# The last batch's attention ahead of older batches' routing, and a mixture-of-experts loop written out pair by pair

## The edit

In steps 7 to 9 the order changes on four engines. TensorE forms the context of batch 7 ahead of the logits of batch 5, and puts `ranks` of batch 5 between the two halves of the projection and `ranks` of batch 6 ahead of the logits of batch 7. DVE has these steps written out (`last_steps`). ACT makes the second norm of batch 7 right behind that of batch 6. GpSimd sends four of the eight scatters of batch 4 in step 6 and the other four in step 7, behind the group norm of batch 7; batch 6 gets row and slot tiles of its own (`h2_mid`, `slot_last0`). The low chunks are spread otherwise. In the expert stage all eight experts are written out with constant numbers, the table holds one packed word per pair, and all four words are loaded at the start. In a tail block ACT and DVE deal with the second half of the hidden values before the next block's rows.

```diff
-SPLIT = 6
+SPLIT = 4
@@ experts
-    def pair(e, last):
-        v = [eng.value_load(tab[0:1, bass.ds(e + half, 1)], min_val=0, max_val=128 * 128 * 64 - 1) for half in range(2)]
-        for half in range(2):
-            expert(e + half, half, not (last and half), *blocks_of(v[half]))
-
-    with eng.Fori(0, E // 2 - 1) as m:
-        pair(m * 2, False)
-    pair(E - 2, True)
+    v = [eng.value_load(tab[0:1, m:m + 1], min_val=0, max_val=32 * 32 * 4096 - 1) for m in range(E // 2)]
+    for m in range(E // 2):
+        full, tails = v[m] >> 17, (v[m] >> 12) & 31
+        again, tail, g0, t0 = blocks(v[m], full, tails)
+        expert(2 * m, 0, True, again, tail, g0, t0)
+        expert(2 * m + 1, 1, m < E // 2 - 1, *blocks(v[m] >> 6, full + again + 1, tails + tail))
@@ TensorE, step
-                if old:
-                    hold(pe, h2T_r, (i - 1) * 2)
...
+                if old and not (cur and not nxt):
+                    logits()
                 if cur:
...
                         pe.matmul(ps[2 + h][:, :], bd[:, h, :], qT[:, h, :], start=True, stop=True).then_inc(c_ps, 1)
+                if old and cur and not nxt:
+                    logits()
...
                     project(0)
+                    if old and not nxt:
+                        ranks()
                     project(1)
@@ ScalarE, step
                 if last and i == B - 1:
-                    wait(act, scat, 16 + (i - 2) * 128)
-                    second_norm(i - 1, q)
+                    second_norm(B - 2, q)
                     high_chunks((1, 2))
+                    second_norm(B - 1, 1 - q)
@@ ScalarE, tail block
+                    high_half(1, NF)
                     turned(g + 1)
-                    high_half(1, NF)
@@ VectorE, steps 7 to 9
+            def last_steps():
+                context_stats(B - 1)
+                keep_averages(B - 1)
+                layer_stats(B - 2, 0, ln2_l, B + 1, bn2)
+                keep_logits(B - 3)
+                two_best(B - 3)
+                routing(B - 3)
+                routed(B - 3, 1)
+                residual(B - 1)
+                layer_stats(B - 1, 0, ln2_l, B + 2, bn2)
+                shift_rows(B - 2, 1, scale_rows(B - 2, 1))
+                low_chunk(0)
+                shift_rows(B - 1, 0, scale_rows(B - 1, 0))
+                keep_logits(B - 2)
+                two_best(B - 2)
+                routing(B - 2)
+                low_chunk(1)
+                routed(B - 2, 0)
+                for n in range(2, 5):
+                    low_chunk(n)
+                keep_logits(B - 1)
+                two_best(B - 1)
+                routing(B - 1)
+                low_chunk(5)
+                routed(B - 1, 1)
...
+            steps(dve, step, -1, B - 2, 2, B - 3)
+            last_steps()
@@ VectorE, tail block
                     mult(1, NF, 5)
+                    low_half(1)
                     turned(g + 1)
-                    low_half(1)
@@ GpSimd, step
+                if isinstance(i, int) and i == B - 2:
+                    scatter(i - 2, q, 0, SPLIT)
+                elif isinstance(i, int) and i == B - 1:
                     roots(i - 1, None, i + 3)
-                    pool.wait_ge(scat, 16 + (i - 2) * 128)
-                    scatter(i - 2, q, 0, SPLIT)
+                    scatter(i - 3, 1 - q, SPLIT)
                     roots(i, None, i + 4)
-                    scatter(i - 2, q, SPLIT)
+                    scatter(i - 2, q)
```

More of the change, by code:

```diff
@@ L273, in adaln_moe_kernel @@
         ident = c("ident")
-        h2_last = kv[:, :, :].rearrange("p a b -> p (a b)")[:, 0:NJ * RW].rearrange("p (a b) -> p a b", a=NJ)
+        h2_last = [t.rearrange("p a b -> p (a b)")[:, 0:NJ * RW].rearrange("p (a b) -> p a b", a=NJ)
+                   for t in (h2_mid[:, :, :], kv[:, :, :])]
         def routed_rows(b, q):
-            return h2_last if isinstance(b, int) and b == B - 1 else h2[q]
+            return h2_last[b - (B - 2)] if isinstance(b, int) and b >= B - 2 else h2[q]
         def xb(b, off=0, n=NJ * D):
@@ L513, in step @@
                     averages()
-                if old and not nxt:
+                if not cur and not prv and old:
                     ranks()
@@ L554, in step @@
                         mm.then_inc(t2_ps, 1)
+                if prv and not cur:
+                    ranks()
             steps(pe, step, -1, B + 1, 2, B - 3)
@@ L732, in step @@
                     first_norm(i + 2)
[L733 to L736, removed]
                 if last and i == B - 1:
                     high_chunks((0,))
-                if last and i == B:
-                    high_chunks((3, 4))
+                if old and last and i != B:
+                    exponents(i - 2)
                 if last and i == B + 1:
@@ L784, in refill @@
                 def refill(n):
-                    if not isinstance(e, int):
+                    if e + 2 < E:
                         hold(act, wp_l, (e + 1) * NCH + n + 1)
@@ L1020, in step @@
                     context_stats(i)
-                if last and cur:
-                    keep_averages(i)
                 if old:
                     two_best(i - 2)
-                if cur and nxt:
+                if cur:
                     keep_averages(i)
@@ L1051, in step @@
-                if last and i == B:
-                    for n in range(1, 6):
-                        low_chunk(n)
-                if cur:
-                    for n in range(2):
-                        dve.wait_ge(o_ps, i * 2 + n + 1)
-                        dve.tensor_tensor(xb(i, n * 2 * D, 2 * D), ps[2 + n][:, :], xb(i, n * 2 * D, 2 * D), ALU.add)\
-                           .then_inc(x1_r, 1)
-                    hold(dve, x1_r, i * 2 + 2)
-            steps(dve, step, -1, B + 1, 2, B - 3)
+                for j in range(NJ):
+                    keep_kv(i + 1, j)
@@ new lines, in step @@
+                if prv:
+                    h = scale_rows(i - 1, q)
+                dve.wait_ge(ktv_ps, i + 2)
+                dve.tensor_tensor(bd[:, :, :].rearrange("p a b -> p (a b)"), ps[6][:, 0:KH * P], c("mask"), ALU.mult)\
+                   .then_inc(bd_r, 1)
+                if prv:
+                    shift_rows(i - 1, q, h)
+                if old:
+                    routed(i - 2, q)
+                if cur:
+                    residual(i)
+            def last_steps():
[23 more added lines that the diff above has]
+                routed(B - 1, 1)
```

79 lines of the change are left out of this document (38 added, 41 removed).

## What the kernel has to compute

```python
h = _layernorm(x) * (1 + ca) + sa
a = jnp.einsum('bthd,bshd->bhts', q, k)            # 32 heads of 8 channels
ctx = jnp.einsum('bhts,bshd->bthd', a, v)
mean = g.mean(axis=(2, 3), keepdims=True)          # g: ctx, per batch and head
gh = (g - mean) * rsqrt(var + EPS) * gn_w + gn_b
x = x + ga * (gh @ out_w.T + out_b)
h = _layernorm(x) * (1 + cb) + sb
logits = h @ gate_w.T                              # 8 experts
routing_weights, selected = phi_routing(logits)    # the best two, with their weights
for e in range(E):
    out += wte[:, e:e + 1] * ((silu(h @ w1[e].T) * (h @ w3[e].T)) @ w2[e].T)
x = x + gb * out
```

## Baseline

| | |
|---|---|
| median of 3 runs | 827.87 us |
| profiled execution | 827.57 us, span 825.9 us |
| mean granted TensorE clock | 0.974 of full |
| TensorE busy | 769.6 us, 93% |
| DVE busy | 457.6 us, 55% |
| ACT busy | 323.6 us, 39% |
| GpSimd busy | 305.4 us, 37% |

### One profiled run, no edit

How to read it: one execution, slowest core, us unless ns; L and a number is a source line. 1 busy time by engine, 2 the same in 40 slices (tenths; PEclk the granted TensorE clock), 3 DMA queues, 4 the chain that set the end, 5 groups by cost and what they waited for, 6 DMA issues and landing times.

```text
span 825.9 us, 13823 instructions
## 1 busy us (share of the span) xinstructions
PE 769.6 (93%) x4424; PEld 658.7 (80%) x4425; DVE 457.6 (55%) x1101; ACT 323.6 (39%) x530; POOL 305.4 (37%) x319
## 2 busy tenths in 40 slices
PE   5999999966499999999999999899999999999995
PEld 4778878845488889887988889788989879897985
DVE  4768888878565446434643743464365446434351
ACT  3454455525163344414442632363253334423240
POOL 2222666655725053243325043404325052343323
PEclk9999999986599999999999999999999999999998
DMA  9501222233857147152713453355237132232212
GB/s 357 187 23 46 98 97 97 98 123 112 278 137 195 30 71 179 34 109 51 204 33 68 128 107 72 70 148 108 45 72 204 35 49 40 38 59 53 46 32 24
DMA packets 44649, 81.80 MB, mean 99 GB/s; under 512 B 5778, under 2 KB 28634, under 8 KB 44354
## 3 DMA queue, kind: packets, MB, share of 16 engines
q0 software_dynamic: 16576, 26.30, 16.6%
q1 hardware_dynamic: 21124, 36.20, 13.2%
q10 hardware_dynamic: 6912, 18.88, 7.7%
HBM read 55.64 MB, written 26.10 MB: 99 GB/s over the span
## 4 chain that ended last, share of the span: by engine, by line
PE 78%; DVE 7%; issue 5%; POOL 4%; ACT 2%; DMA 1%; DVEq 0%; ACTq 0%; SPq 0%; POOLq 0%
PE ps L580 44%; PE ps L592 21%; PE ps L489 3%; POOL xg L1211 2%; PE ps L564 2%; PE ps L616 2%; PE ps L539 1%; DVE st L848 1%; PE ps L479 1%; DMA rows<-xg 1%; PE ps L531 1%; POOL rs L1193 1%; PE ps L463 1%; DVE h L1041 1%; PE ps L631 1%
## 5 line engine op out<-in xcount | busy, mean ns | idle before, releaser
L1270 POOL DMA_INDIRECT out<-ysb,rowid x67 | 106.2, 1585 | 331.7 <-DVE ysb L1136 295.1
L580 PE MATMUL ps<-xhi,whi 128*128 128x512 f32 x512 | 161.9, 397 | 6.7 <-issue 6.7
L795 ACT ACTIVATE sg<-ps 128x512 f32<-128x512 f32 x128 | 76.5, 598 | 224.7 <-PE ps L580 224.7
L580 PE MATMUL ps<-xhi,wlo 128*128 128x512 f32 x512 | 161.6, 397 | 0.0
L580 PE MATMUL ps<-xlo,whi 128*128 128x512 f32 x512 | 161.0, 395 | 0.0
L1119 DVE TENSOR_TENSOR hf<-ps,sg 128x512 f32<-128x512 f32 x128 | 88.6, 692 | 128.9 <-ACT sg L795 128.9
L592 PE MATMUL ps<-whi,hhi 128*128 128x256 f32 x512 | 144.7, 283 | 0.0
L592 PE MATMUL ps<-wlo,hhi 128*128 128x256 f32 x512 | 143.7, 281 | 0.0
L592 PE MATMUL ps<-whi,hlo 128*128 128x256 f32 x512 | 143.5, 280 | 0.0
L1108 DVE TENSOR_TENSOR hlo<-hf,hhi 128x512 fp32r<-128x512 f32 x128 | 88.6, 692 | 69.8 <-ACT hhi L774 69.8
L580 PEld LDWEIGHTS ps<-xhi,whi 128*128 128x128 f32 x512 | 95.4, 189 | 29.3 <-issue 7.6
(11 more groups left out here) (184 smaller groups left out, 899.5 us busy)
## 6 DMA issues: line engine op xcount, KB each, us to landing
raw<-we ACTq DMA_DIRECT2D x48, 384.0 KB, 4.2
rows<-xg SPq DMA_DIRECT2D x20, 512.0 KB, 3.9
raw<-we SPq DMA_DIRECT2D x16, 384.0 KB, 5.8
xg<-padt SPq DMA_DIRECT2D x8, 532.0 KB, 5.6
out<-X SPq DMA_DIRECT2D x8, 512.0 KB
modb<-modscr SPq DMA_DIRECT2D x8, 384.0 KB, 3.9
X<-x SPq DMA_DIRECT2D x1, 2560.0 KB, 17.9
X<-x SPq DMA_DIRECT2D x3, 512.0 KB, 11.3
```

What stands on the lines that cost most here:

```text
L580: mm = pe.matmul(ps[f % 2 * 2 + n_][:, :], a[:, at:at + P], b_[:, k, :], start=(k == 0 and a is hi and b_ is xhi), stop=(k == KH - 1 and b ...
L795: act.activation(sg[:, f % 2, :], ps[f % 2 * 2][:, :], ACT.Silu).then_inc(sg_r, 1)
L1270: pool.indirect_dma_start(out, bass.IndirectOffsetOnAxis(ap=rowid[:, t:t + 1], axis=0), ysb[:, t, :], None, bounds_check=B * S - 1, oob_is ...
```

## Expected

TensorE was taken to bound the experts, and a chain of waits the crossing into them. Crossing +2.6, pair borders -4.6 and tail blocks -2.7 sum to -4.7 on 827.57: 822.9, stated as 823.0, range 819.2 to 827.0.

## Timing with the edit

Change in run time: -0.41%.

The changed kernel took 824.41 us (median of 5, 824.18 to 826.60), the kernel before on the same chip 828.26 us (median of 5, 827.46 to 829.20). The ratio is 0.9959, 95% interval 0.9946 to 0.9972: faster by 0.28 to 0.54%. Forecast were 823.0 in a range of 819.2 to 827.0. The profiled execution took 824.40, its span is 822.7, against 827.57 and 825.9: 3.2 us less. The executions of one kernel fall into two groups about 1.2 us apart that go with the mean granted clock (the kernel before, over all its executions timed beside the experiments: 827.14 to 828.17 at 0.972 and more, 828.27 to 829.62 at 0.971 and less), and the profiled ones of both kernels, at 0.974 and 0.969, are of the quicker group of each, so that the spans differ by 3.2 where the medians differ by 3.85.

A forecast was written before the change was run, and what follows sets the result against it.

The forecast's parts named there:

- a crossing that loses: Between attention and experts: first expert matmul at 223.5 instead of 220.86, +2.6 us, bounds -0.4 to +7.
- Group norm 4.2 earlier: Last batch in the crossing: group norm starts at 176.5 instead of 180.74, projections at 180.0 instead of 184.2.
- Normalised rows at 194.8: Batch 7: layer statistics at 190.75 plus an unchanged 4.0 for roots and norm; rows 4.3 earlier than 199.1.
- Last routing at 210.8: Routing of batch 7 ends at 210.8 against 210.93 before, so the last batch's gain is spent: about 0.
- Rows landed at 218.3: First expert's rows: asked for at 213.5 behind low chunk 5, load takes 4.8, landed at 218.3 instead of 215.99.
- Loads +0.9, first one slow: TensorE's sequencer at the experts' start: four register loads instead of two cost 0.9 more, only the first slow.
- Pair borders -4.6: Expert stage: three issue gaps go, 3.85, and blocks behind them shorten, 0.8; sum 4.6, bounds 3.5 and 4.7.
- Tail blocks 3 x 0.9: Three tail blocks: TensorE's wait for hlo shrinks by 0.9 each, 2.7 in all, bounds 2.0 and 3.3.
- A: Rival: the crossing does not lose, last routing near 209, experts start near 220.5, 819.9 us; chance 0.14.
- B: Rival: pair borders keep their gaps, as loads were only 0.6 of 1.35; 827.5 us, no change; chance 0.10.
- C: Rival: code run for the first time stalls all seven expert borders, 832.9 us; 0.09 including a crossing losing over 8.

The follow-up runs named there:

- e8_chunks_in_gaps: e5_loads_split with ScalarE's high halves made earlier and the low chunks put into DVE's waits, only chunk 5 left between the last two routings; 822.34 us.
- e5_loads_split: e4_rows_early with one register word loaded ahead of expert 0 and the other three between experts 0 and 1; 822.95 us.
- e1_crossing: The kernel before with only the new order of steps 7 to 9 (SPLIT, low chunks), experts still looped, old tail block; 832.07 us.
- e7_low5_late: The kernel before with only low chunk 5 moved behind the last routing; 830.66 us against 828.11.
- e2_experts: The kernel before with only the written-out experts, packed table words and four register loads at the start; 825.70 us.
- e4_rows_early: The changed kernel with the first expert's rows asked for after low chunk 1 instead of after low chunk 5; 823.01 us.
- e10_after_warm: The changed kernel with idle matmuls, their result unread, put where TensorE waits in the crossing; 820.58 us.
- e12_all: The changed kernel with first rows asked for after low chunk 1, register words loaded one at a time, and idle matmuls in the crossing; 821.31 us.

## Review

### Why the prediction was right, and where its steps were not

The forecast lay 1.4 below the time measured. The two big terms, a crossing that loses and pair borders that gain, came as forecast; that the crossing came out within 0.3 is partly luck, as two misses in it cancelled. By its own steps:

- **Group norm 4.2 earlier.** gT at 179.71 for 180.0: right. Layer statistics of batch 7 at 189.99 for 190.75: a little earlier still.
- **Normalised rows at 194.8.** This step missed: 195.77. I gave roots and norm the 4.0 they took before. DVE's timeline and GpSimd's, first in the changed kernel, show what was different:

```profile
189.90 1.22 DVE L1009 TENSOR_TENSOR h_mid<-h_mid,modb 128x1024 f32<-128x1024 f32 x1
191.15 1.23 DVE L1014 TENSOR_TENSOR h_mid<-h_mid,modb 128x1024 f32<-128x1024 f32 x1
192.30 0.95 DVE L992 TENSOR_TENSOR wlo<-raw,whi 128x768 fp32r<-128x768 f32 x1
...
190.29 0.92 POOL L1220 TENSOR_SCALAR ve<-mv 128x4 f32<-128x4 f32 x1 [3.21 <-DVE nm L859]
191.39 1.89 POOL L1222 TENSOR_TENSOR rs<-ve,C 128x4 f32<-128x4 f32 x1 [0.18 <-POOL ve L1220]
```

  and the same two operations before, beside DVE's small routing operations (194.67 to 197.56):

```profile
195.09 0.25 POOL L1191 TENSOR_SCALAR ve<-mv 128x4 f32<-128x4 f32 x1
195.53 1.08 POOL L1193 TENSOR_TENSOR rs<-ve,C 128x4 f32<-128x4 f32 x1 [0.18 <-POOL ve L1191]
```

  The two took 2.81 instead of 1.33, and each ends just behind the end of a long DVE operation of two inputs (191.21 after 191.12; 193.28 after 193.25). The longer operations go with the new order in every profile: 0.92 and 1.89 in all seven kernels with the new order, 0.23 to 0.26 and 1.04 to 1.10 in all seven with the old one. In e8_chunks_in_gaps, where three low chunks and not one stand there on DVE, GpSimd's third operation (nm) takes 0.72 too, where it takes 0.20 in e5_loads_split. No run changed those DVE operations alone, so the rows point at them as the cause but do not isolate it. The Trainium skill (SBUF — State Buffer, Terms) says that DVE and GpSimd arbitrate for one pair of ports, locked for a whole instruction, and that the loser waits fully; these ends agree with it.
- **Last routing at 210.8.** 211.47 (211.29 + 0.18), 0.7 late, inherited from the step above. That the gain is spent before the last routing held.
- **Rows landed at 218.3.** Missed: asked for at 213.74 (13.5 expected), they took 6.01, not 4.8, and landed at 219.75. I had argued that fewer low chunks ahead of the load would shorten it; but the DMA engines were full meanwhile, as the last but one column of its windows shows, and e1_crossing and e7_low5_late had 6.33 and 7.08:

```profile
216.00:218.00 2.00, 0.00 (x0) 0.00 (x0) 1.76 (x9) 0.00 (x0) 1.68 (x2) 0.50 0.89 273
218.00:220.00 2.00, 0.12 (x1) 0.15 (x2) 1.24 (x2) 0.00 (x0) 1.70 (x2) 0.50 1.13 353
```

- **Loads +0.9, first one slow.** Missed the other way. TensorE's four loads start from 219.9 to 222.1, the first 0.15 behind the landing and not 0.6, and none took over 0.572; with the rows so late the way over ScalarE's own load (0.65) and its copy, which I had called shorter, is the one in the chain, up to 223.02, with 0.71 of "issue" behind it. The two misses cancelled, which is luck: 223.73 for 223.5, crossing +2.87 for +2.6. e2_experts and e4_rows_early show what four loads cost where the rows do not cover them: 1.6 to 2.0.
- **Pair borders -4.6.** Right: no gap, 3.85, and blocks of 22.41 instead of 22.66, together 4.6. That a block is slower behind a gap holds in the runs too: in all fourteen profiles the 96 matmuls take 22.66 to 22.68 behind a gap and 22.39 to 22.45 elsewhere, the first block apart.
- **Tail blocks 3 x 0.9.** The term was too large: 0.72, 0.71 and 0.75 together 2.2 (from the end of the block ahead to the end of a tail block's last matmul, in the chain, 11.60, 11.61 and 11.70 before, and 10.88, 10.90 and 10.95 now). From the end of the transposes (372.11) to TensorE's start (373.64) it is 1.53, where I had put 1.38. The wait is 0.48, not 0.3.
- **The first block.** It was in no term, though the earlier trace rows showed its start at the low clock. It took 24.72 for 23.93, +0.8, as more of it ran at the low clock. With the tail blocks' 0.5 and the crossing's 0.3 this makes 1.6, the difference of 1.5 between 822.9 and the profiled 824.40 but for rounding.

Of the rivals: A (the crossing does not lose) was wrong as its last routing was 211.5, not 209. e10_after_warm comes nearest to its condition: with idle matmuls the last routing is at 209.04 and the whole 3.8 faster, but the clock was still low from 199 to 209, and the first expert matmul is at 222.01, not 220.5, as the rows, asked for at 211.30, took 6.20 and not 3.9. B (borders keep gaps) is excluded by the chain. C (code that is run for the first time stalls) too. The queues that fetch instructions carried more (packets, MB); first before, then now:

```profile
q8 instruction: 15, 0.25, 0.1%
q14 instruction: 22, 0.18, 0.1%
```

```profile
q8 instruction: 24, 0.39, 0.2%
q14 instruction: 33, 0.27, 0.1%
```

These are 57 packets where there were 37, and no border has a piece of the chain for it. The rule cited with C (Runtime: NRT & Kernel Launch, Instruction fetch mechanics, in the Trainium skill), that a taken branch outside the fetched window stalls, would have had experts without a tail block stall at their jump, if it leads out of the window. The border at 663.28 shows 0.0, so such a stall was not seen here. What the border cost before fits the loads and their arithmetic: e5_loads_split brings a gap of 1.61 back in straight code by three loads alone.

### What to carry to other kernels

When a step is moved, look for the transfer that waits for its release: here one low chunk of 0.9 us, moved behind a routing, cost 2.6 us, because a row load hung on it through SyncE's queue. Judge the parts of a change in the order in which their waits end, and not by their sum: a late transfer hid the cost of four register loads, and it came out as soon as the transfer was early. And price the low clock of a crossing separately, with its share in the first block behind: here idle matmuls against it took off as much as the whole change (3.8 us).

### What the runs showed of the hardware that was not expected

- TensorE's sequencer was only 1.5 us ahead of the array at a border, though matmuls stood in a row; a register load of 0.3 with its arithmetic cost 0.24 to 0.45 there, three cost 1.61, and the 96 matmuls behind any such gap took 0.26 more than others (22.66 for 22.40), in e5_loads_split at a granted clock of 1.00. Why they do was not found out.
- The same register load took 0.30 in the experts, 0.31 to 0.57 at 220 to 222, and, where it started right behind the writing of the table, 0.85 to 1.61. What makes it slow there was not tested. The Trainium skill (DMA: Bandwidth & Descriptors, Latency and other measured facts) has a floor of about 600 ns; the measured 0.30 lies under it, so that it is no floor for these loads.
- GpSimd's operations on 128x4 elements took 0.92 and 1.89 instead of 0.25 and 1.08 beside long DVE operations, the same in each of seven profiles.
- Idle matmuls, put where TensorE waits, took 3.8 and 2.9 us off; in e12_all, with five fewer and an earlier start of the experts, the clock fell in the first expert block (0.53 and 0.61), and its runs spread over 3 us.
